# An attention and expert-layer kernel with the key and query splits, the value turn and the query statistics placed at other points of a visit

**Profiler page.** One profiled execution on the slowest core, in us unless ns is written; L12 is line 12 of the kernel. 1 busy time (PEld: TensorE's weight loads), 2 busy tenths in 40 slices (PEclk: granted clock), 3 DMA queues, 4 the chain that ended last, 5 costly groups with the idle time before them and its releaser, 6 DMA issues. The chain is left out here.

```text
span 2151.8 us, 26863 instructions
## 1 busy us (share of the span) xinstructions
PE 2087.6 (97%) x10150; PEld 1511.5 (70%) x10150; DVE 1032.1 (48%) x1914; ACT 679.6 (32%) x1187; POOL 472.7 (22%) x591
## 2 busy tenths in 40 slices
PE   3999999999989999999999999999999999999997
PEld 1455555555557788878888888888887788888775
DVE  5788989898844343233324324423332342333211
ACT  1666666666533132122213212312211231221110
POOL 3334444444332103010310301111031011101101
PEclk9999999999999999999999999999999999999999
DMA  9877778777545426125322613622532252241101
GB/s 148 168 165 183 173 184 179 182 178 179 107 152 145 96 82 140 21 42 128 70 38 83 136 21 80 132 45 40 128 69 41 60 132 45 40 128 29 20 3 20
DMA packets 177962, 215.89 MB, mean 100 GB/s; under 512 B 33807, under 2 KB 105487, under 8 KB 177808
## 3 DMA queue, kind: packets, MB, share of 16 engines
q1 hardware_dynamic: 154128, 173.21, 34.5%
q0 software_dynamic: 22240, 37.92, 9.2%
q10 hardware_dynamic: 1440, 2.70, 0.5%
HBM read 113.93 MB, written 68.29 MB: 85 GB/s over the span
## 5 line engine op out<-in xcount | busy, mean ns | idle before, releaser
L1551 DVE SCALAR_TENSOR_TENSOR hlo<-ps_h,hhi 128x512 fp32r<-128x512 f32 x256 | 177.2, 692 | 937.4 <-ACT hhi L1428 901.5
L1428 ACT ACTIVATE hhi<-ps_h 128x512 fp32r<-128x512 f32 x256 | 153.7, 600 | 1128.4 <-PE ps_h L1692 1114.9
L1690 PE MATMUL ps_h<-xhi,w1hi 128*128 128x512 f32 x1024 | 405.0, 396 | 2.2 <-PEq L1277 1.3
L1709 PE MATMUL ps_y<-w2hi,hhi 128*128 128x512 f32 x1024 | 404.0, 394 | 1.5 <-issue 0.8
L1710 PE MATMUL ps_y<-w2lo,hhi 128*128 128x512 f32 x1024 | 404.0, 395 | 1.4 <-issue 1.4
L1691 PE MATMUL ps_h<-xlo,w1hi 128*128 128x512 f32 x1024 | 404.7, 395 | 0.0
L1692 PE MATMUL ps_h<-xhi,w1lo 128*128 128x512 f32 x1024 | 404.3, 395 | 0.0
L1711 PE MATMUL ps_y<-w2hi,hlo 128*128 128x512 f32 x1024 | 403.9, 394 | 0.0
L668 DVE TENSOR_REDUCE nmax<-ps_s 128x1 f32<-128x512 f32 x512 | 328.9, 678 | 62.1 <-PE ps_s L1050 54.3
L447 ACT ACTIVATE probs<-ps_t 128x512 f32<-128x512 f32 x504 | 266.5, 613 | 133.0 <-PE ps_t L1003 129.5
L1690 PEld LDWEIGHTS ps_h<-xhi,w1hi 128*128 128x128 f32 x1024 | 192.6, 188 | 50.0 <-issue 3.9
(11 more groups left out here) (194 smaller groups left out, 1967.1 us busy)
## 6 DMA issues: line engine op xcount, KB each, us to landing
raw<-in_L_ffn_w SPq DMA_DIRECT2D x128, 512.0 KB
qst<-qhi SPq DMA_DIRECT2D x64, 256.0 KB, 7.5
xin<-dispatched SPq DMA_DIRECT2D x60, 256.0 KB, 5.9
kst<-khi SPq DMA_DIRECT2D x52, 256.0 KB, 6.4
xt<-in_x SPq DMA_DIRECT2D x32, 256.0 KB, 3.0
ct<-in_ctx SPq DMA_DIRECT2D x32, 256.0 KB, 4.2
qst<-qlo SPq DMA_DIRECT2D x32, 256.0 KB, 8.2
xres<-in_x SPq DMA_DIRECT2D x32, 256.0 KB, 4.5
```

What stands on the lines that cost most here:

```text
L1428: nc.scalar.activation(hhi[k % 2][:], ps_h[k % 3][:], ACT.Relu).then_inc(hhi_ready, 1)
L1551: nc.vector.scalar_tensor_tensor(hlo[k % 2][:], ps_h[k % 3][:], 0.0, hhi[k % 2][:].bitcast(F32), ALU.max, ALU.subtract).then_inc(h_ready, 1)
L1690: nc.tensor.matmul(to, w1hi[:, c, fs], xhi[n % 2][:, c, :], start=(c == 0), stop=False)
L1709: nc.tensor.matmul(ps_y[b][:], hhi[k % 2][:, bs], w2hi[:, f, :], start=(f == 0), stop=False)
```

**Starting point.**

| what | value |
|---|---|
| median of 3 runs | 2154.31 us (2147.97 to 2155.99) |
| the profiled execution: time, span | 2153.56 us, 2151.8 us |
| TensorE busy, share of the span | 2087.6 us, 97% |
| VectorE | 1032.1 us, 48% |
| ScalarE | 679.6 us, 32% |
| GpSimd | 472.7 us, 22% |
| 200 to 300 us, granted clock 1.00: TensorE, VectorE, ScalarE, GpSimd busy | 99.17, 89.65, 62.19, 45.79 us |
| 700 to 1200 us: TensorE, VectorE busy | 498.19, 175.50 us |

**Computes.**

```python
# x, ctx: (16, 256, 512); 8 heads of 32 rows; softmax over 512 keys
h = layernorm(x)
s = SCALE * log(k_length)                  # one factor per batch
a = softmax(s * einsum('bhdq,bhdk->bhqk', h, ctx))
x = x + einsum('bhqk,bhdk->bhdq', a, ctx)  # keys and values are both ctx
h = layernorm(x)                           # 4096 rows of 512
p = softmax(h @ Wg)                        # 8 experts, top 2, capacity 1280 rows each
x = x + sum over the two experts of gate * (relu(h_e @ w1[e]) @ w2[e])
```

**Patch.** Five orders change, and no operation is added or left out. TensorE turns the values in front of chunk 3, not of chunk 2, and ScalarE copies them out there. ScalarE splits the keys of group s+2 at the end of chunk 0, ahead of the copy of the finished sums, not at the end of chunk 1. It splits the queries at the end of chunk 2, not of chunk 3. VectorE takes the query statistics at step 3 of chunk 0, not at step 1. The turns of the PSUM banks follow.

```diff
--- before.py
+++ after.py
@@ -71,7 +71,7 @@
         for c in range(NC4):
             if c == 2 and live(s - 5):
                 t_turn["x2t", s - 5] = len(t_turn) + 1
-            if c == 2 and live(s - 1):
+            if c == 3 and live(s - 1):
                 t_turn["vt", s - 1] = len(t_turn) + 1
             for i in range(HPG):
                 if live(s):
@@ -505,11 +505,11 @@
                             for h in range(2):
                                 nc.scalar.activation(lexp[:, h, :], lg[n % 2][:, h, :], ACT.Exp, bias=lmax[:, h:h + 1]
                                                      ).then_inc(rt["lexp"], 1)
+                    if c == 0 and s >= 0 and live(s + 2):
+                        keys_high(s + 2)
                     if c == 0 and live(s - 3):
                         sums_out(s - 3)
-                    if c == 1 and s >= 0 and live(s + 2):
-                        keys_high(s + 2)
-                    if live(s + 2) and c == (1 if s < 0 else 3):
+                    if live(s + 2) and c == (1 if s < 0 else 2):
                         g = s + 2
                         act.wait_ge(q_ready, g + 1)
                         nc.scalar.activation(qhi[g % 2][:], qf[:], ACT.Copy).then_inc(qhi_ready, 1)
@@ -689,7 +689,7 @@
                             nc.vector.bn_aggr(st2[g % 2][:, 6:8], st2[g % 2][:, 0:6]).then_inc(var2, 1)
                         if (c, i) == (1, 1) and live(s - 1):
                             maxima_turned(s - 1)
-                        if (c, i) == (0, 1) and live(s + 2):
+                        if (c, i) == (0, 3) and live(s + 2):
                             q_stats(s + 2)
                         if (c, i) == (1, 1) and pair_in(s):
                             n = (s - 7) // 2 + 1
```

**Effect.** The kernel now needs 1.3% more time.

The changed kernel takes 2180.03 us, the kernel before on the same chip 2153.32 us: a ratio of 1.0126, 95% interval 1.0106 to 1.0146, slower by 26.7 us.

What follows compares the result with a forecast made beforehand. TensorE was taken to set the pace in the visits, held up by ScalarE and VectorE. About +2 us in the visits and 3 us off in the first ones sum to close to nothing: 2153 us, range 2140 to 2162.

Steps and rivals of the forecast that it cites:

- the key split moves into idle time: Visits, ScalarE ahead of chunk 2: moving work away there should remove 15.1 us of bank waits, 0.69 us a visit.
- VectorE's queue, not ScalarE, gates chunk 2: Odd visit, chunk 2: the bank-freeing maximum ends at 292.3, the load follows at 292.38, whatever ScalarE does; nothing gained.
- bank waits of 15.1 us: TensorE's weight loads, 100 to 500 us: 11.1 us waiting for ScalarE on turned rows, 4.0 us on values.
- an even visit would gain 0.25 us: Chunk 2: last turned tile loaded 0.7 us sooner, about 0.45 us returned in chunk 3; fourteen visits give 3.5 us.
- an odd one would lose up to 0.45 us to the moved turn: Chunk 3: the values' turn, moved there, costs up to 0.45 us a visit; thirteen visits cost up to 5.9 us.
- about 2 us in all: Visits: 3.5 us back in fourteen even ones against up to 5.9 us lost in thirteen odd, about +2 us.
- The 3 us from earlier loads in the first visits: First visits: earlier splits bring the stacked loads forward, put at 3 us off.
- The rival named, most of 19 us gained,: Visits: VectorE gates less, as TensorE feeds it sooner; most of 19 us gained, 2138 us; faster by over 0.5%: 0.28.

Runs made afterwards that it cites:

- the run with fillers: Changed kernel plus seven small multiplications of zeros on TensorE in odd visits, ahead of the third score tile of chunk 2: 2167.81 us against 2151.32, ratio 1.0086.

**Why the prediction was wrong.**

The forecast was 2153 us, with a range of 2140 to 2162, so no change to speak of; slower by over 0.5% was given the smallest chance, 0.17. The kernel took 2180.03 us, 26.7 us more than before.

- **The main cause is a collision of VectorE with GpSimd that the early key split makes.** ScalarE's high part of the keys releases GpSimd's low part, and a residual sum follows it there at once, 1.28 us each. Split at the end of chunk 1, they ran behind two small routing operations of VectorE; split at the end of chunk 0, they run during them, and these take 0.96 and 1.02 us, not 0.17 and 0.15. With the key split alone moved the kernel before lost 21.0 us (2172.02 against 2151.06). With the changed kernel as it is and only GpSimd's low part held until VectorE was past those operations, the time was 2154.93 us against 2152.95: 25 of the 27 us came back.
- **The step that failed** is "the key split moves into idle time". It was true of ScalarE and said nothing of what the split releases. The idle time of the engine whose work is moved was looked at, and not the engine behind it: the sum has no term for GpSimd. GpSimd had waited 19.7 us for the key split between 100 and 500 us, 22 times, and this wait was what held it clear of the routing operations; when another wait was put in its place, they took 0.17 and 0.15 us again.
- **Why it costs so much.** The prediction had rightly found that in an odd visit VectorE's queue, not ScalarE, gates chunk 2. The collision puts 0.79 + 0.87 = 1.66 us into just that queue, ahead of the maximum that frees TensorE's bank: 20 us over the 12 odd visits in which keys are still split. The operation that had collided before, 0.71 us, sat behind that maximum, and its 0.54 us returned buy nothing. When the collision was shifted behind the gating maxima it cost nothing that can be measured, although one operation then took 1.19 us.
- **The clock adds to it.** After the long wait, in three of the twelve odd visits, the granted clock falls to half for a few us, and over 100 to 560 us it is 0.99 against 1.00. With small multiplications put inside that wait it stayed at 1.00, and 26 visits took 484.0 us and not 489.1. So of the 26.3 us lost in them about 5 are the clock, and by the kernel with GpSimd held back (465.6 us for the same stretch, 2.8 more than before) about 18 are the direct delay, 1.5 us in each of 12 odd visits. The other 3 are what the rest of the change costs.
- **The rest of the sum was read rightly.** It was forecast that most of the bank waits of 15.1 us would turn into waits for VectorE, that an even visit would gain 0.25 us and that an odd one would lose up to 0.45 us to the moved turn, about 2 us in all. With only GpSimd held back in the changed kernel, the stretch from the copy of the turned rows in an even visit to the next took 17.2 us and not 17.5, and that from an odd visit 18.7 and not 18.2. With the value turn alone moved the whole kernel took 4.4 us more (2155.46 against 2151.06), the waits for VectorE rising from 13.7 to 30.7 us.
- **The 3 us from earlier loads in the first visits came at most by half.** The prediction gives no row for them. The sixth visit's copy of the turned rows began at 111.9 us and not at 112.4: 0.5 us. With the key split put back in the changed kernel it began at 113.4, so the early split was worth 1.5 us there.
- **Query split and query statistics** cost nothing that can be seen: with the key split put back and these left as changed, the kernel took 2155.87 us, and the value turn alone 2155.46.
- **The rival named, most of 19 us gained,** had the sign wrong as well: with the value turn alone moved, 11.7 of the 15.1 us of ScalarE's waits went and the kernel was no faster, since VectorE's stood right behind them. No rival for a slower kernel was named, though it was given a chance of 0.17.

The Trainium skill, "SBUF — State Buffer", section "Who interferes with whom", has the mechanism: VectorE's second port pair is GpSimd's, an operation of VectorE with two SBUF inputs contends for it with a GpSimd operation that reads SBUF, one in a 2-port mode with any, and the one that issues second fully blocks. The trace agrees: `pr`, with two SBUF inputs, starts 0.36 us behind GpSimd's operation and ends 0.03 us after it, while a maximum that reads PSUM beside the same operation keeps its 0.67 us. `xrow<-tok`, with one SBUF input, ends within 0.02 us of GpSimd's next operation; by that section it would have to be in a 2-port mode, which no trace here shows.

What stays open is why the clock falls in some odd visits and not in all, and 4 us in the expert layer of the run with fillers.

**What to carry to other kernels.**

Before moving an operation into an engine's idle time, follow what it releases, engine by engine, and look at what runs beside that: a wait on an idle engine can be what keeps it off a shared resource. A tiny operation of VectorE can last until the GpSimd operation that it meets is over, so look for small ones whose duration differs between two profiles, place them where nobody waits for VectorE, or hold GpSimd back with one semaphore; that wait was worth 25 us here. And when one partner's wait ends within a fraction of a us of another's, removing it gains only up to the second.

**What the runs showed of the hardware that was not expected.**

- A VectorE operation on 2 elements a partition took 1.02 us beside a GpSimd sum of two SBUF tiles and 0.15 us without one; one on 16 elements 0.96 and 0.17, and another on 16 elements 1.19 us and 0.17. Not all are held: the search for the largest values in those 16, beside the same GpSimd sum, kept its 0.24 us.
- A wait of TensorE of 1.95 us between busy stretches was followed, in three visits of twelve, by a few us at 1.2 GHz, as from 415 to 420 us in the changed kernel (granted clock 0.59). With fourteen small matmul instructions inside the wait, 1.7 us in all, the clock stayed at 1.00 from 100 to 560 us.
- Shortening the wait is no cure by itself: with one of the two long operations moved away the longest wait was 1.4 us and not 2.4 (1.0 and not 1.9 of TensorE itself), the clock fell in eight of twelve odd visits and not in three, and over the same 460 us it was lower, 0.97.
